# Column sums of attention moved from TensorE to GpSimd, ScalarE and adding DMAs, with scores in a ring of three bank pairs

## Chip, core and metric

One Trainium2 chip, one of its cores. The metric is the device time of one launch in microseconds (us). The compute engines of a core are TensorE (PE in the profile, its weight loads PEld), VectorE (DVE), ScalarE (ACT) and GpSimd (POOL); SyncE (SP) issues DMAs. Each works through its own instructions in order and waits on semaphores for the others. Matmuls write to PSUM, which has eight banks of 512 f32 columns in each of 128 partitions.

## The reference

x is 2048 tokens by 256. Sixteen attention heads of depth 128, then a feed-forward part with ternary weights; each adds its layer norm to x.

```python
qkv = einsum('bsh,hf->bsf', x, w_qkv)          # of layernorm(x)
scores = einsum('bhqd,bhkd->bhqk', q, k) / sqrt(D_HEAD)
probs = softmax(scores, axis=-1)
values = einsum('bhqk,bhkd->bhkd', probs, v)   # k is in both: probs summed over the queries, times v
out = einsum('bsf,fh->bsh', values, w_o)
x = x + layernorm(out)
x = x + layernorm(gelu(layernorm(x) @ w1q.T + b1) @ w2q.T + b2)   # w1q, w2q: each weight as -1, 0 or 1
```

Of the 2048 x 2048 probabilities of a head only the **column sums** are wanted: for each key the sum over all queries. Row k of the head's v is scaled by sum k.

## The kernel before

**Precision.** Operands are split into a rounded part `_hi` and a rest `_lo` in float32r, and each product is three matmuls (`product`, L468): hi x hi, hi x lo, lo x hi.

**Units.** A head is 16 units of 128 queries, numbered u or r. Per unit TensorE makes scores against all 2048 keys: four banks of 512 columns, three matmuls each. VectorE takes each bank's maximum (L926) and from the four the negated row maximum `negmax` (L930). ScalarE makes the exponentials bank by bank into `probs` (two unit buffers) and a row sum of each bank with them (L738). VectorE adds the four sums and takes the reciprocal `rinv` (L936, L938). Bank 0 of every other unit is the spare fifth bank; the scores of the other banks wait for the exponentials of the unit before.

**Column sums.** Nine units of a head go through TensorE (`sums_over_queries`, L525): four matmuls with `rinv` as the one-column weight and 512 probabilities each, into `ps_c`; the profile has each of these f32 matmuls twice. The seven units of `BY_POOL` (1, 3, ... 13) are multiplied by `rinv` on ScalarE into `weighted` (L750; for four of them GpSimd multiplies the last 512 of 2048 columns, L376), added up on GpSimd (L392), and their sum goes through TensorE once at the next head's start (L533). ScalarE copies the sums into `c_row`, TensorE turns them into columns (`turn_columns`, L558), VectorE copies `c_col`.

**Other products.** Between units TensorE computes, for this head and the next, q, k and v in four chunks each (six matmuls of 512 columns) and eight pieces y of the output (six of 256 columns). ScalarE makes `v_hi`; VectorE makes `q_hi`, `k_hi`, all `_lo` parts and adds y times `c_col` to `acc` (L952). GpSimd splits the weights and quantises w1 and w2 (L353 to L359), most of it in the last head.

**Order.** It is written out by hand: each engine has a `slot` (or `head`) function that names what comes behind which unit. Heads 0 to 15 follow one another, then a tail with the last head's output, norms and the feed-forward part.

## Time and profile before

| | us |
|---|---|
| median of 3 runs (lowest, highest) | 1419.97 (1419.51, 1420.83) |
| the profiled execution | 1421.37 |
| its span, first to last instruction | 1419.4 |
| busy: TensorE | 1376.0 (97%) |
| busy: VectorE | 1179.5 (83%) |
| busy: ScalarE | 984.0 (69%) |
| busy: GpSimd | 689.0 (49%) |
| scores of heads 1 to 14 | 100.70 to 1199.36 |

The granted TensorE clock was 0.997 of the full 2.4 GHz over the span. The engines' busy times overlap, so they don't add up to the span; a matmul's row reaches from its start to its modelled end, longer than its turn on the engine.

### The profile page before, as it was taken

What the parts mean: (1) busy time and instruction counts of PE and PEld (TensorE: products, weight loads), DVE (VectorE), ACT (ScalarE), POOL (GpSimd) and SP (SyncE); (2) the same over time, 40 slices, a digit from 0 to 9 for tenths busy, and PEclk for the clock granted to TensorE, in tenths of its full rate; (3) what the DMA queues carried; (4) which work ended last, traced back from release to release, by engine and by line L of the source; (5) the groups of instructions that cost most, each with busy time, mean ns of one, the idle gap of its engine ahead of it and who ended that gap; (6) DMA issues with size and microseconds to landing.
All of it is one profiled execution on the core that took longest, in us unless ns stands there. A gap on an engine that the chain in (4) does not pass through costs nothing.

```text
span 1419.4 us, 20895 instructions
## 1 busy us (share of the span) xinstructions
PE 1376.0 (97%) x7282; PEld 1008.3 (71%) x7282; DVE 1179.5 (83%) x2661; ACT 984.0 (69%) x2336; POOL 689.0 (49%) x354
## 2 busy tenths in 40 slices
PE   5999999999999999999999999999999999997998
PEld 4667767777767777676777777777767677665988
DVE  7988889888888888888888888888888888777873
ACT  2787767686777777776768778686777777553443
POOL 4363526264453626263544535261635457981443
PEclk9999999999999999999999999999999999999999
DMA  3100000000000000000000000000000000010001
GB/s 100 54 15 8 9 1 16 0 9 8 8 9 8 9 8 9 1 9 7 8 9 8 9 8 9 1 15 1 8 9 8 1 23 8 23 45 16 23 17 36
DMA packets 16008, 20.33 MB, mean 14 GB/s; under 512 B 1440, under 2 KB 11808, under 8 KB 15904
## 3 DMA queue, kind: packets, MB, share of 16 engines
q1 hardware_dynamic: 15904, 19.01, 4.3%
q8 instruction: 57, 0.93, 0.3%
q14 instruction: 47, 0.39, 0.1%
HBM read 16.91 MB, written 2.10 MB: 13 GB/s over the span
## 4 chain that ended last, share of the span: by engine, by line
PE 90%; DVE 5%; issue 2%; ACT 1%; POOL 1%; DMA 0%; POOLq 0%; DVEq 0%; ACTq 0%
PE ps_s L468 53%; PE ps_x L468 25%; PE ps_c L525 10%; DVE qmax L926 2%; PE ps_c L533 1%; PE ps_s L558 1%; DVE stats L837 1%; ACT probs L738 1%; DVE tmp L849 0%; DVE probs L849 0%; POOL rstd L306 0%; POOL hid_lo L443 0%; DMA acc<-in_x 0%; ACT weighted L750 0%; PE ps_s L492 0%
## 5 line engine op out<-in xcount | busy, mean ns | idle before, releaser
L738 ACT ACTIVATE probs<-ps_s,negmax 128x512 f32<-128x512 f32 x1024 | 690.8, 687 | 328.1 <-DVE negmax L930 320.2
L926 DVE TENSOR_REDUCE qmax<-ps_s 128x1 f32<-128x512 f32 x1024 | 690.3, 687 | 159.4 <-PE ps_s L468 157.0
L392 POOL TENSOR_TENSOR weighted_sum<-weighted,weighted_sum 128x2048 f32<-128x2048 f32 x90 | 415.0, 4611 | 406.7 <-ACT weighted L750 295.6
L468 PE MATMUL ps_s<-k_hi,q_hi 128*128 128x512 f32 x1024 | 419.8, 410 | 0.3
L468 PE MATMUL ps_s<-k_hi,q_lo 128*128 128x512 f32 x1024 | 401.3, 392 | 0.0
L468 PE MATMUL ps_s<-k_lo,q_hi 128*128 128x512 f32 x1024 | 400.0, 391 | 0.0
L468 PEld LDWEIGHTS ps_s<-k_hi,q_hi 128*128 128x128 f32 x1024 | 191.6, 187 | 187.6 <-ACT probs L738 80.1
L468 PEld LDWEIGHTS ps_s<-k_hi,q_lo 128*128 128x128 f32 x1024 | 192.2, 188 | 44.2
L468 PEld LDWEIGHTS ps_s<-k_lo,q_hi 128*128 128x128 f32 x1024 | 192.6, 188 | 27.3
L738 ACT ACTIVATION_READ_ACCUMULATOR probs<-ps_s,negmax 128x1 f32 x1024 | 207.3, 202 | 0.0
L525 PE MATMUL ps_c<-probs,rinv 128*1 128x512 f32 x1208 | 157.3, 592 | 5.8 <-DVE rinv L938 5.8
L750 ACT ACTIVATE weighted<-probs,rinv 128x2048 f32<-128x2048 f32 x90 | 162.1, 1801 | 0.0
L952 DVE SCALAR_TENSOR_TENSOR acc<-ps_x,c_col,acc 128x256 f32<-128x256 f32 x248 | 108.0, 477 | 1.4 <-PE ps_x L468 1.4
L376 POOL TENSOR_TENSOR weighted_sum<-probs,rinv 128x512 f32<-128x512 f32 x15 | 15.6, 1040 | 186.9 <-DVE rinv L938 186.9
L468 PE MATMUL ps_x<-xt_hi,wqk_hi 128*128 128x512 f32 x248 | 97.2, 392 | 0.0
L468 PE MATMUL ps_x<-xt_lo,wqk_hi 128*128 128x512 f32 x248 | 97.2, 392 | 0.0
L468 PE MATMUL ps_x<-xt_hi,wqk_lo 128*128 128x512 f32 x248 | 96.5, 389 | 0.0
L468 PE MATMUL ps_x<-wo_hi,v_hi 128*128 128x256 f32 x248 | 71.3, 287 | 3.3 <-DVE v_lo L959 3.0
L468 PE MATMUL ps_x<-wo_lo,v_hi 128*128 128x256 f32 x248 | 70.1, 283 | 0.0
L468 PE MATMUL ps_x<-wo_hi,v_lo 128*128 128x256 f32 x248 | 69.9, 282 | 0.0
L306 POOL TENSOR_TENSOR rstd<-var_eps,neg_half 128x4 f32<-128x4 f32 (+1 forms) x20 | 18.4, 921 | 88.3 <-DVE var_eps L846 88.3
L811 ACT ACTIVATE probs<-ps_s,b 128x256 f32<-128x256 f32 x64 | 26.7, 469 | 48.9 <-PE ps_s L468 48.9
(124 smaller groups left out, 1787.4 us busy)
## 6 DMA issues: line engine op xcount, KB each, us to landing
wqk_raw<-in_w_qk SPq DMA_DIRECT2D x16, 256.0 KB, 2.6
ffn_raw<-in_w SPq DMA_DIRECT2D x16, 256.0 KB, 3.0
acc<-in_x SPq DMA_DIRECT2D x4, 512.0 KB, 5.8
wv_raw<-in_w_v SPq DMA_DIRECT2D x16, 128.0 KB, 2.0
wo_raw<-in_w_o SPq DMA_DIRECT2D x16, 128.0 KB, 2.0
x_stage<-in_x SPq DMA_DIRECT2D x4, 512.0 KB, 4.7
out<-acc SPq DMA_DIRECT2D x8, 256.0 KB, 2.1
b<-in_b SPq DMA_DIRECT2D x1, 128.0 KB, 6.3
```

Source lines behind the costliest of these rows:

```text
L306: pool.tensor_tensor(rstd[:, tiles], var_eps[:, tiles], neg_half[:, 0:n], ALU.pow).then_inc(ln_rstd, 1)
L376: pool.tensor_tensor((weighted if i else weighted_sum)[:, ACT_KEYS:TOKENS], probs[:, u % 2, ACT_KEYS:TOKENS], rinv[:, u % 2:u % 2 + 1].bro ...
L392: pool.tensor_tensor(weighted_sum[:, :], weighted[:, :], weighted_sum[:, :], ALU.add).then_inc(weighted_added, 1)
L468: ins = pe.matmul(ps, a, b, start=first and i == 0, stop=last and i == n - 1)
L525: ins = pe.matmul(ps_c[32 * b:32 * b + 1, :], rinv[:, u % 2:u % 2 + 1], probs[:, u % 2, b * BANK:(b + 1) * BANK], start=u == 0, stop=stop)
L533: ins = pe.matmul(ps_c[32 * b:32 * b + 1, :], ones[:, 0:1], weighted_sum[:, b * BANK:(b + 1) * BANK], start=False, stop=True)
L558: ins = pe.matmul(ps_s[:, 0, 4 * s:4 * s + 4], c_row[:, s * P:(s + 1) * P], ident[:, 0:P:32], start=True, stop=True)
L738: act.activation(probs[:, r % 2, b * BANK:(b + 1) * BANK], ps_s[:, score_bank(r, b), :], ACT.Exp, bias=negmax[:, r % 2:r % 2 + 1], scale=1 ...
L750: act.activation((weighted if i else weighted_sum)[:, keys], probs[:, u % 2, keys], ACT.Copy, scale=rinv[:, u % 2:u % 2 + 1]).then_inc(wei ...
L811: act.activation(hidden[:, c % 2, f * CHUNK:(f + 1) * CHUNK], ps_s[:, f // 2, (f % 2) * CHUNK:(f % 2 + 1) * CHUNK], ACT.Gelu, bias=b1[:, f ...
L926: dve.tensor_reduce(qmax[:, r % 2, bank:bank + 1], ps_s[:, score_bank(r, bank), :], AX_X, ALU.max).then_inc(qmax_done, 1)
L952: ins = dve.scalar_tensor_tensor(out=acc[:, tile, :], in0=rows[:, s * HID:(s + 1) * HID], scalar=c_col[:, a, b:b + 1], in1=acc[:, tile, :] ...
```

## The change

- **Column sums.** Of a head's units 14 are now summed off TensorE. The even ones (`BY_ACT`, 0 to 12) are scaled by ScalarE in place and added on GpSimd into `pool_sum`; the odd ones (`BY_DMA`, 1 to 13) are scaled by GpSimd with a `tensor_scalar` and added by DMAs with an adding write (`accum_op`), issued from GpSimd, into `dma_sum`. TensorE sums units 14 and 15 and the two sum rows in one place, behind unit 3 of the next head (`column_sums`). In the last head units 8 to 15 are summed on TensorE.
- **Buffers.** `probs` has seven unit buffers instead of two, `rinv` eight slots. An exponential waits for the scaling, adding or summing of the unit seven before (`buffer_free`).
- **Scores** stand in a ring of three pairs of banks (`ring_pair`), and a pair waits for the exponentials of the pair three before; the sums and the turned columns take one place in the ring behind unit 3. An exponential covers a pair, 1024 columns. Row sums are made for two units at once.
- **Products** alternate between the two other banks (`product_bank`), at places written out in `others`, and each waits for the reader of the product two before. ScalarE makes `q_hi` and `k_hi`.
- **Weights.** Those of q and k are loaded and split apart. Quantised w1 and w2 are made piece by piece in heads 1 to 14, stored to DRAM and loaded again at the end.

The core of the diff:

```diff
-    BY_POOL = list(range(1, UNITS - 2, 2))
-    ADDS = len(BY_POOL) - 1
-    SHARED = [u for u in BY_POOL if u % 4 == 1]
-    ACT_KEYS = (BANKS - 1) * BANK
-    PE_SUMS = UNITS - len(BY_POOL) + 1
+    PAIR = 2 * BANK
+    PAIRS = 3
+    SUM_SLOT, TURN_SLOT = 3, 4
+    BUFS = 7
+    BY_ACT = [0, 2, 4, 6, 8, 10, 12]
+    BY_DMA = [1, 3, 5, 7, 9, 11, 13]
+    BY_PE = [14, 15]
+    BY_ACT_LAST = [0, 2, 4, 6]
+    BY_DMA_LAST = [1, 3, 5, 7]
+    BY_PE_LAST = list(range(8, UNITS))
+    SCALES = len(BY_ACT)
...
+    def ring_pair(r, j):
+        return (2 * r + j + (1 if r > SUM_SLOT else 0)) % PAIRS
+    SUM_PAIR = (2 * SUM_SLOT + 2) % PAIRS
+    def buffer(h, u):
+        return (UNITS * h + u) % BUFS
...
+    def product_before_in_bank(kind, h, i):
+        n = PRODUCT_NUMBER[kind, h, i]
+        if n < 2:
+            return None
+        return PRODUCTS[n - 2] if n <= LAST_QUERIES + 1 else PRODUCTS[n - 1]
...
+                if bank % 2 == 0:
+                    j = bank // 2
+                    if r == SUM_SLOT + 2 and j == 0 and h > 0:
+                        pe.wait_ge(c_col_done, h)
+                    else:
+                        need(pe, exp_done, 2 * UNITS * h + 2 * r + j - (1 if r == SUM_SLOT + 1 else 2))
...
+            def column_sums(h):
+                pe.wait_ge(exp_done, 2 * UNITS * (h + 1) + 2 * SUM_SLOT)
+                sum_unit(h, 14, sum_bank, True).then_inc(c_added, 1)
+                sum_unit(h, 15, sum_bank, False).then_inc(c_added, 1)
+                sum_pool_adds(h, sum_bank, False)
+                sum_dma_adds(h, sum_bank, False, True)
...
+            def others(h, r, bank):
+                inner, after = h > 0, h < LAST
+                if r == 0 and bank == 1:
+                    queries(h, 1)
+                if r == 1 and bank == 1 and after:
+                    keys(h + 1, 0)
+                if r == 2 and bank == 1 and inner:
+                    values(h - 1, 0)
+                if r == 3 and bank == 0 and after:
+                    keys(h + 1, 1)
+                if r == SUM_SLOT and bank == 3 and inner:
+                    column_sums(h - 1)
+                if r == TURN_SLOT and bank == 3 and inner:
                     turn_columns(h - 1)
...
+                if r == 4 and bank == 3:
+                    queries(h, 2)
+                if r == 6 and bank == 1 and inner:
+                    output(h - 1, 0)
+                    output(h - 1, 1)
+                if r == 6 and bank == 3 and inner:
+                    values(h - 1, 1)
+                if r == 7 and bank == 3 and after:
+                    keys(h + 1, 2)
+                if r == 8 and bank == 1 and inner:
+                    output(h - 1, 2)
+                if r == 9 and bank == 0 and inner:
+                    output(h - 1, 3)
+                if r == 10 and bank == 0:
+                    queries(h, 3)
+                if r == 11 and bank == 1 and inner:
+                    values(h - 1, 2)
+                if r == 12 and bank == 0 and after:
+                    keys(h + 1, 3)
+                if r == 12 and bank == 3:
+                    if inner:
+                        output(h - 1, 4)
...
+                if r == 14 and bank == 0 and after:
+                    queries(h + 1, 0)
+                if r == 14 and bank == 3 and inner:
+                    values(h - 1, 3)
+                if r == 15 and bank == 1 and inner:
+                    output(h - 1, 6)
+                if r == 15 and bank == 3 and inner and after:
+                    output(h - 1, 7)
...
-            def exp_unit(n, r):
-                act.wait_ge(max_ready, n + 1)
-                for b in (1, 2, 3, 0):
-                    act.activation(probs[:, r % 2, b * BANK:(b + 1) * BANK], ps_s[:, score_bank(r, b), :], ACT.Exp,
-                                   bias=negmax[:, r % 2:r % 2 + 1], scale=1.0,
-                                   accum_out=rowsum[:, r % 2, b:b + 1]).then_inc(exp_done, 1)
...
+            def exp_pair(h, r, j):
+                if j == 0:
+                    act.wait_ge(max_ready, UNITS * h + r + 1)
+                    buffer_free(h, r)
+                act.activation(probs[:, buffer(h, r), j * PAIR:(j + 1) * PAIR], score_pair(r, j), ACT.Exp,
+                               bias=negmax[:, r % 2:r % 2 + 1], scale=1.0,
+                               accum_out=rowsum[:, r % 4, j:j + 1]).then_inc(exp_done, 1)
+            def scale_unit(h, u):
+                act.wait_ge(rinv_ready, sums_of_pair(h, u))
+                if u == BY_ACT[0]:
+                    need(act, pool_sum_read, h)
+                rows = probs[:, buffer(h, u), :]
+                act.activation(rows if u else pool_sum[:, :], rows, ACT.Copy,
+                               scale=rinv[:, u % RING:u % RING + 1]).then_inc(act_scaled, 1)
...
+            def scale_unit(h, u):
+                i = BY_DMA.index(u)
+                pool.wait_ge(rinv_ready, sums_of_pair(h, u))
                 if i == 0:
-                    need(pool, c_added, PE_SUMS * h)
-                elif i > 1:
-                    pool.wait_ge(weighted_added, ADDS * h + (i - 1))
-                pool.tensor_tensor((weighted if i else weighted_sum)[:, ACT_KEYS:TOKENS], probs[:, u % 2, ACT_KEYS:TOKENS],
-                                   rinv[:, u % 2:u % 2 + 1].broadcast_to([P, TOKENS - ACT_KEYS]),
-                                   ALU.mult).then_inc(bank_weighted, 1)
...
+                    need(pool, dma_sum_read, h)
+                rows = probs[:, buffer(h, u), :]
+                pool.tensor_scalar(rows if i else dma_sum[:, :], rows, rinv[:, u % RING:u % RING + 1], 1.0,
+                                   ALU.mult, ALU.mult).then_inc(pool_scaled, 1)
+            def add_by_dma(h, u):
+                i = BY_DMA.index(u)
+                pool.wait_ge(pool_scaled, SCALES * h + i + 1)
+                if i > 1:
+                    pool.wait_ge(dma_added, 16 * (ADDS * h + i - 1))
+                pool.dma_start(dma_sum[:, :], probs[:, buffer(h, u), :], accum_op=ALU.add).then_inc(dma_added, 16)
+            def add_scaled(h, u):
+                i = BY_ACT.index(u)
+                pool.wait_ge(act_scaled, SCALES * h + i + 1)
+                need(pool, pool_added, ADDS * h + i - 1)
+                pool.tensor_tensor(pool_sum[:, :], probs[:, buffer(h, u), :], pool_sum[:, :], ALU.add).then_inc(pool_added, 1)
...
                 for r in range(UNITS):
...
+                    if r == 0:
+                        product("q", h, 1)
+                    if r == 1 and after:
+                        product("k", h + 1, 0)
+                    if r == 2 and inner:
+                        product("v", h - 1, 0)
+                    exp_pair(h, r, 0)
+                    if r == 6 and inner:
+                        product("v", h - 1, 1)
+                    if r == 11 and after:
+                        product("k", h + 1, 3)
+                    exp_pair(h, r, 1)
+                    if r == 3 and h == 0:
+                        scale_unit(h, 0)
+                    if r == 3 and inner:
+                        scale_unit(h, 0)
+                        copy_row(h - 1, sum_bank)
+                    if r == 3 and after:
+                        product("k", h + 1, 1)
+                    if r == 3:
+                        scale_unit(h, 2)
+                    if r == 4:
+                        product("q", h, 2)
+                    if r in (6, 8, 10, 12, 14) and r - 2 in by_act(h):
+                        scale_unit(h, r - 2)
+                    if r == 6 and after:
+                        product("k", h + 1, 2)
+                    if r == 9:
+                        product("q", h, 3)
+                    if r == 10 and inner:
+                        product("v", h - 1, 2)
+                    if r == 13 and after:
+                        product("q", h + 1, 0)
+                    if r == 13 and inner:
+                        product("v", h - 1, 3)
...
-            def row_sum(n, u):
-                dve.wait_ge(exp_done, BANKS * (n + 1))
-                dve.tensor_reduce(total[:, u % 2:u % 2 + 1], rowsum[:, u % 2, :], AX_X, ALU.add).then_inc(sum_step, 1)
-                dve.wait_ge(sum_step, n + 1)
-                dve.reciprocal(rinv[:, u % 2:u % 2 + 1], total[:, u % 2:u % 2 + 1]).then_inc(rinv_ready, 1)
...
+            def row_sums(h, u):
+                pairs = sums_of_pair(h, u)
+                dve.wait_ge(exp_done, 4 * pairs)
+                two = slice(u % 4, u % 4 + 2)
+                dve.tensor_reduce(total[:, two], rowsum[:, two, :], AX_X, ALU.add).then_inc(sum_step, 1)
+                dve.wait_ge(sum_step, pairs)
+                dve.reciprocal(rinv[:, u % RING:u % RING + 2], total[:, two]).then_inc(rinv_ready, 1)
...
+            sp.wait_ge(quantised_stored, 16 * (HEADS - 1))
+            sp.wait_ge(s_ready, BANKS * UNITS * LAST)
+            sp.dma_start(k_hi[:, 0, :].bitcast(F32), w_quantised[0][0]).then_inc(w1_loaded, 16)
+            sp.dma_start(k_lo[:, 0, :].bitcast(F32), w_quantised[0][1]).then_inc(w1_loaded, 16)
+            sp.wait_ge(c_added, len(BY_PE) * LAST + BY_PE_LAST.index(13) + 1)
+            sp.dma_start(w2_hi[:, :, :].bitcast(F32).rearrange("p f d -> p (f d)"), w_quantised[1][0]).then_inc(w2_loaded, 16)
+            sp.dma_start(w2_lo[:, :, :].bitcast(F32).rearrange("p f d -> p (f d)"), w_quantised[1][1]).then_inc(w2_loaded, 16)
```

**GpSimd** in head 1. Before (rows print line, operation, output, inputs and size), from its first unit on:

```order
L376 TENSOR_TENSOR weighted_sum<-probs,rinv 128x512
L392 TENSOR_TENSOR weighted_sum<-weighted,weighted_sum 128x2048
L312 TENSOR_TENSOR wv_hi<-wv_raw,ones 128x256
L314 TENSOR_TENSOR wv_lo<-wv_raw,wv_hi 128x256
L312 TENSOR_TENSOR wo_hi<-wo_raw,ones 128x256
L314 TENSOR_TENSOR wo_lo<-wo_raw,wo_hi 128x256
L376 TENSOR_TENSOR weighted<-probs,rinv 128x512
L392 TENSOR_TENSOR weighted_sum<-weighted,weighted_sum 128x2048 x2
```

Now, from the end of the head's quantising to the first addition, after which scaling, DMA and addition come again five times:

```order
L426 TENSOR_TENSOR quantised<-tmp,quantised 128x256
L428 DMA w_quantised<-quantised 128x2x256
L437 TENSOR_SCALAR dma_sum<-probs,rinv 128x2048
L437 TENSOR_SCALAR probs<-probs,rinv 128x2048
L445 DMA dma_sum<-probs 128x2048
L451 TENSOR_TENSOR pool_sum<-probs,pool_sum 128x2048
```

One addition per two units has become a scaling, the issue of an adding DMA and an addition; the splits now stand ahead of a head's units, with a piece of quantising.

**TensorE**, the first sums of a head. Before, behind head 1's unit 0:

```order
L468 MATMUL ps_x<-xt_lo,wqk_hi 128x512
L468 MATMUL ps_x<-xt_hi,wqk_lo 128x512
L525 MATMUL ps_c<-probs,rinv 1x512 x4
L533 MATMUL ps_c<-weighted_sum,ones 1x512 x4
L468 MATMUL ps_s<-k_hi,q_hi 128x512
L468 MATMUL ps_s<-k_lo,q_hi 128x512
```

Now, behind head 1's unit 3:

```order
L533 MATMUL ps_s<-k_lo,q_hi 128x512
L533 MATMUL ps_s<-k_hi,q_lo 128x512
L612 MATMUL ps_s<-probs,rinv 1x512 x8
L612 MATMUL ps_s<-pool_sum,ones 1x512 x4
L612 MATMUL ps_s<-dma_sum,ones 1x512 x4
L533 MATMUL ps_s<-k_hi,q_hi 128x512
```

All that is left of a head's column sums stands in one place, x8 being two units.

**ScalarE** about the start of a head's scalings. Before, in head 1:

```order
L738 ACTIVATE probs,rowsum<-ps_s,negmax 128x512 x8
L757 ACTIVATE c_row<-ps_c 128x512
L738 ACTIVATE probs,rowsum<-ps_s,negmax 128x512 x4
L763 ACTIVATE v_hi<-ps_x 128x512
L738 ACTIVATE probs,rowsum<-ps_s,negmax 128x512 x4
L750 ACTIVATE weighted_sum<-probs,rinv 128x1536
L738 ACTIVATE probs,rowsum<-ps_s,negmax 128x512 x8
L750 ACTIVATE weighted<-probs,rinv 128x2048
```

Now, from head 1's units 2 and 3:

```order
L875 ACTIVATE probs,rowsum<-ps_s,negmax 128x1024 x4
L884 ACTIVATE pool_sum<-probs,rinv 128x2048
L890 ACTIVATE c_row<-ps_s 128x512
L834 ACTIVATE k_hi<-ps_x 128x512
L884 ACTIVATE probs<-probs,rinv 128x2048
L875 ACTIVATE probs,rowsum<-ps_s,negmax 128x1024 x2
L838 ACTIVATE q_hi<-ps_x 128x512
```

Two scalings, the sums' copy and a copy of keys now stand between the exponentials of units 3 and 4.

## Rows read from the trace of the kernel before

**Rows 1.** Page: busy time of TensorE; the chain by line.
```profile
PE 1376.0 (97%) x7282; PEld 1008.3 (71%) x7282; DVE 1179.5 (83%) x2661; ACT 984.0 (69%) x2336; POOL 689.0 (49%) x354
...
PE ps_s L468 53%; PE ps_x L468 25%; PE ps_c L525 10%; DVE qmax L926 2%; PE ps_c L533 1%; PE ps_s L558 1%; DVE stats L837 1%; ACT probs L738 1%; DVE tmp L849 0%; DVE probs L849 0%; POOL rstd L306 0%; POOL hid_lo L443 0%; DMA acc<-in_x 0%; ACT weighted L750 0%; PE ps_s L492 0%
```

**Rows 2.** Stretches: length, each engine's busy us, clock, DMA share, GB/s.
```profile
444.69:523.23 78.54, 78.54 (x401) 56.50 (x400) 67.36 (x150) 58.60 (x140) 36.67 (x17) 1.00 0.02 8
30.77:100.70 69.93, 66.76 (x308) 43.51 (x306) 63.17 (x140) 54.14 (x129) 29.71 (x12) 1.00 0.11 35
1199.36:1279.14 79.78, 78.31 (x412) 50.97 (x413) 60.72 (x136) 46.57 (x133) 69.42 (x54) 1.00 0.10 31
```

**Rows 3.** Timeline, TensorE, head 6: start, length, instruction.
```profile
522.10 0.39 PE L468 MATMUL ps_x<-xt_hi,wv_hi 128*128 128x512 f32 x1
...
523.23 0.39 PE L468 MATMUL ps_x<-xt_hi,wv_lo 128*128 128x512 f32 x1
...
531.53 0.28 PE L468 MATMUL ps_x<-wo_hi,v_hi 128*128 128x256 f32 x1
...
532.12 0.28 PE L468 MATMUL ps_x<-wo_hi,v_lo 128*128 128x256 f32 x1
...
533.64 0.39 PE L468 MATMUL ps_s<-k_lo,q_hi 128*128 128x512 f32 x1
```

**Rows 4.** Timeline, TensorE, head 1: two units' sums, later the turn.
```profile
104.69 0.39 PE L468 MATMUL ps_x<-xt_hi,wqk_lo 128*128 128x512 f32 x1
...
107.17 0.40 PE L468 MATMUL ps_s<-k_lo,q_hi 128*128 128x512 f32 x1
...
118.91 0.39 PE L468 MATMUL ps_s<-k_hi,q_lo 128*128 128x512 f32 x1
...
120.15 0.28 PE L468 MATMUL ps_x<-wo_lo,v_hi 128*128 128x256 f32 x1
```

**Rows 5.** Timeline, four engines: from scores to the next scores.
```profile
525.09 0.39 PE L468 MATMUL ps_s<-k_hi,q_lo 128*128 128x512 f32 x1
...
525.52 2.75 DVE L926 TENSOR_REDUCE qmax<-ps_s 128x1 f32<-128x512 f32 x4 [0.84 <-PE ps_s L468]
...
528.50 0.69 ACT L738 ACTIVATE probs<-ps_s,negmax 128x512 f32<-128x512 f32 x1 [1.77 <-DVE negmax L930]
...
529.33 0.19 PEld L468 LDWEIGHTS ps_s<-k_hi,q_hi 128*128 128x128 f32 x1 [0.17 <-ACT probs L738]
```

**Rows 6.** Groups of instructions: busy us, mean ns, idle before.
```profile
L738 ACT ACTIVATE probs<-ps_s,negmax 128x512 f32<-128x512 f32 x1024 | 690.8, 687 | 328.1 <-DVE negmax L930 320.2
...
L750 ACT ACTIVATE weighted<-probs,rinv 128x2048 f32<-128x2048 f32 x45 | 90.8, 2017 | 0.0
...
L750 ACT ACTIVATE weighted<-probs,rinv 128x1536 f32<-128x1536 f32 x45 | 71.3, 1584 | 0.0
...
L763 ACT ACTIVATE v_hi<-ps_x 128x512 fp32r<-128x512 f32 x64 | 38.9, 608 | 16.7 <-PE ps_x L468 16.7
...
L895 DVE TENSOR_SCALAR q_hi<-ps_x 128x512 fp32r<-128x512 f32 x63 | 42.9, 680 | 0.0
```

**Rows 7.** The same groups on GpSimd.
```profile
L392 POOL TENSOR_TENSOR weighted_sum<-weighted,weighted_sum 128x2048 f32<-128x2048 f32 x90 | 415.0, 4611 | 406.7 <-ACT weighted L750 295.6 <-issue 110.9
...
L376 POOL TENSOR_TENSOR weighted<-probs,rinv 128x512 f32<-128x512 f32 x45 | 46.8, 1040 | 22.3 <-DVE rinv L938 21.6
...
L314 POOL TENSOR_TENSOR wqk_lo<-wqk_raw,wqk_hi 128x512 fp32r<-128x512 f32 x16 | 20.6, 1289 | 1.3
...
L353 POOL TENSOR_SCALAR tmp<-ffn_raw,half_scale 128x512 f32<-128x512 f32 x7 | 11.0, 1571 | 0.6
...
L358 POOL CAST k_hi<-tmp 128x512 fp32r<-128x512 f32 x4 | 2.4, 610 | 0.3
```

**Rows 8.** DMA issues: how many, KB each, us to landing.
```profile
wqk_raw<-in_w_qk SPq DMA_DIRECT2D x16, 256.0 KB, 2.6
...
x_stage<-in_x SPq DMA_DIRECT2D x4, 512.0 KB, 4.7
```

764 lines of the change are left out of this document (431 added, 333 removed).

## The prediction

> **What bounds the kernel now.** I read the page first. TensorE is busy for 97% of the span and its lines make some 90% of the chain that ended last; a tenth of the chain is one line, L525, the column sums [rows 1]. The busy share alone proves little, since a matmul's row is longer than its turn. So I took one head from GpSimd's first addition to the next (444.69 to 523.23), by stretches: 78.54 us, in which TensorE is busy throughout, VectorE for 67.4, ScalarE for 58.6, GpSimd for 36.7 [rows 2]. Then what TensorE's instructions cost in turn, from the starts of neighbours. Five 512-column matmuls start in 1.13 us, so one takes 0.226; five 256-column ones in 0.59, so 0.118. From the start of the last output matmul to that of the second score matmul behind one unit's sums are 1.52 us; less 0.118 and 0.226 a unit's column sums cost 1.18 [rows 3]. Two units in a row cost 2.48 - 0.45 = 2.03, so a second one costs 0.85. The turn of the columns costs 1.24 - 0.226 - 0.118 = 0.90 [rows 4].
>
> A head is then: 192 score and 72 projection matmuls (264 x 0.226 = 59.7), 48 of the output (5.7), eight single sums and a double one (8 x 1.18 + 2.03 = 11.5), the turn (0.9). The sum is 77.8 of 78.54 us. TensorE has no slack in a head, and whatever is taken from it comes off the time until something else is late.
>
> **What TensorE loses.** The after-kernel has one group of four unit sums per head (units 14, 15, `pool_sum`, `dma_sum`) behind unit 3: 1.18 + 3 x 0.85 = 3.7 in place of 11.5. TensorE's floor is 59.7 + 5.7 + 3.7 + 0.9 = 70.0 us per head.
>
> **What VectorE loses.** `q_hi` and `k_hi` go to ScalarE, 8 x 0.68 us [rows 6]: 67.4 - 5.4 = 62.0 us, and the row sums made by twos take a little more off. It isn't the bound over a head, but it is within a unit: four bank maxima take 2.75 and the step to ScalarE 0.23 [rows 5], so a unit with two further operations of 0.68 needs 4.3.
>
> **What ScalarE does.** An exponential of 512 columns is 687 ns long and takes 690.8 / 1024 = 0.67 us in turn; 512 more columns cost 2017 - 1584 = 433 ns by the copies of 2048 and 1536 [rows 6]. A pair is then 1.12 long and takes 1.10 in turn, a unit 2.2 instead of 2.7: 16 x 0.5 = 8 less. Eight more copies from PSUM at 0.608 and the four scalings that grow from 1536 to 2048 columns add 4.9 + 1.7. So 58.6 - 8 + 6.6 = 57 us in all.
>
> **The new wait: the ring of three pairs.** A unit's second pair needs the exponentials of the first pair of the unit before. Once round this loop, from rows of the kernel before: six matmuls 5 x 0.226 + 0.39 = 1.52 to the last result, 0.04 to VectorE, 0.69 for the last maximum, 0.23 to ScalarE, 0.83 from an exponential's start to TensorE's release (528.50 to 529.33) plus 0.43 for the longer one, 0.09 to the first matmul [rows 5]. That is 3.83 us per unit. TensorE's work between two second pairs is 12 x 0.226 = 2.72 and the product put there, mostly 4.08, at least 3.4 in one unit (8 to 9). So the ring alone costs about 0.4 us per head. What else is late, unit by unit: ScalarE has 4.08 - 2.2 = 1.9 us per unit to spare, and behind unit 6 it gets 3.2 (scaling 2.02, v_hi and k_hi), behind unit 10 2.6. The surplus over what those intervals give enters the loop, 0.65 + 0.55. Ahead of unit 14's exponentials stands the copy of `v_hi`, whose product TensorE issues only behind unit 14's scores: ready 2.9 us after the second pair starts, copied at 3.55, where the exponential could start at 2.5; the loop is 4.9 there against 4.8 of TensorE's own work, 0.1. VectorE's crowded units 6 and 7 (two products and two row updates in each direction) cost 0.1 to 0.2 more, and small waits for banks I put at 0.3. In all 70.0 + 0.4 + 1.2 + 0.1 + 0.2 + 0.3 = 72.2 us per head. Behind unit 3 ScalarE has 5.3 us of other work, but TensorE's 3.7 us of sums cover it; without them it would cost 3.
>
> **What GpSimd gets, where nothing of before shows the price.** Per head six additions at 4.61 = 27.7 [rows 7], and the splits and the quantising, 15 operations on 256 columns; at 512 such take 0.6 to 1.6 us, so half the width 0.77 on average, 11.5. New are seven scalings of 2048 columns, s each, and the issue of seven DMAs, d each. For s the rows give bounds. The addition grows from 1.29 us at 512 columns to 4.61 at 2048, by 3.6; with the same growth a one-input cast (0.61) gives 2.2, the product with a broadcast column (1.04), which before used for this very scaling, 3.7, and the comparison, also a TENSOR_SCALAR, 5.6 [rows 7]. I take 2.2 to 3.7, say 3: the comparison has to make a 1.0 out of a truth value, a multiplication doesn't. For d no row is near; an issue is part of the time to landing, and 256 KB landed 2.6 us after theirs [rows 8]: d lies between 0 and 2.6, I take 1. GpSimd then has 7 x (3 + 1) + 39.2 = 67.2 us, under 72.2: hidden, and it stays hidden while s + d is under 4.7. The units' buffers aren't the limit: seven buffers leave five to six units (20 us) between a row sum and the reuse.
>
> The Trainium skill (GPSIMD Engine Reference, section 3.1 Elementwise) gives 1.03 cycles per element for loops of up to two operations, which would be an s of 1.8 us and 59 us for GpSimd. The sum stays as it is.
>
> **The adding DMAs.** Each is 1 MB from SBUF into SBUF, D us long, and GpSimd waits for it before it issues the next, so the seven-unit chain takes at least 6 D. It may start when the row sum of unit 3 is there: 2.72 + 3.7 us from unit 3's second pair to unit 4's, and 3 more to the third maximum of unit 4, 9.4. The first is issued a scaling and an issue later, at 13.4, and all must be in when TensorE sums behind unit 3 of the next head, at 72.2 + 1.4. So D may be (73.6 - 13.4) / 6 = 10.0 us. Rows: 256 and 512 KB landed in 2.6 and 4.7 us [rows 8]. 1 MB takes no less than 4.7, with 2.1 per further 256 KB 8.9, and if reading the second operand counts in full up to 17.8. I take 8.9, to which the rows are nearest: hidden, with little room.
>
> **Ends of the kernel.** Head 0 takes 69.93 us, TensorE busy for 66.8 [rows 2]. Its nine column sums go, then the loop binds: eight intervals of 4.08 and eight of 3.83 make 63.3, and unit 4's first pair, which takes a place out of turn, and ScalarE's work behind unit 3 add 2.5: 66, 4 less. Head 15 takes 79.78; 17 unit sums become 9 inside it and products for a next head are absent as before: 70.5, 9.3 less. Behind it stand four sums after the last row sum where one stood: 3 x 0.85 = 2.5 more. The loads of the quantised weights and of x behind them (3 MB) have some 18 us until they are wanted, and stay hidden.
>
> **The sum.** Heads 1 to 14 go from 1098.7 us (100.70 to 1199.36) to 14 x 72.2 = 1010.8, 87.9 less. With 4 + 9.3 - 2.5 that is 98.7 us off the profiled execution's 1421.4, 1322.7. The median of the runs is 1.4 lower: 1321 us.
>
> **Rivals.**
> GpSimd binds mildly, s + d of 4.7 to 5.8: each 0.1 us is 0.7 per head, 10 us in all, so 1321 to 1400. For: three unknown prices on one in-order engine with 5 us of room. Against: the cast row and the 36.7 us that it is busy now.
> GpSimd scales at the comparison's rate, s = 5.6, d = 1: 7 x 6.6 + 39.2 = 85.4 per head, 13.2 above the forecast's; 1321 + 14 x 13.2 = 1506, slower than before. The place is the row scaling in each pair of units; the sign turns at 79.2 per head, s + d = 5.7. ScalarE would then be seen waiting for `dma_added` and `pool_added`.
> The adding DMA reads its destination too and takes twice the copy's time. With D = 12: 13.4 + 72 - 1.4 = 84 per head, 1321 + 14 x 11.8 = 1486; with D = 17.8 far more. The sign turns at D = 11.2. For: two operands have to come in. Against: the four `x_stage` loads of 512 KB come in pieces of 1 KB and from outside SBUF, the adding one in rows of 8 KB, which may be the quicker. The Trainium skill (Collectives: The Full Stack, section The bandwidth ceiling) says that an adding DMA is limited by its two source reads, which speaks for this rival.
> TensorE stays at its floor, the stalls of the ring all filled: 14 x 2.2 less, 1290.
> The change doesn't do what it says, the sums' matmuls staying: the order shows them gone, 1 in 100 at most.
>
> **Chances.** Forecast with its neighbourhood (1298 to 1345, per head 70.5 to 74): 0.55. GpSimd or the DMAs bind mildly, 1345 to 1400: 0.20. Slower through the scaling 0.10, through the DMAs 0.08. Under 1298: 0.05. No change: 0.02. So faster by over 0.2% 0.80, within 0.2% (2.8 us, about what runs of this kernel can tell from none) 0.02, slower 0.18. The range 1298 to 1400 holds 0.75 to 0.8.
>
> **What would show it.** Right: heads 72 us apart, ps_s from L612 (sums) under 5% of the chain, the GpSimd scaling's row at 2.2 to 3.7 us, DMAs landing in under 10, waits of exponentials for `negmax`, not for DMAs. Wrong: an exponential or a sum matmul released by a DMA or by GpSimd, a head above 74, VectorE's wait for `v_hi` or `k_hi` growing to microseconds.

## The result and the profile after

The changed kernel takes **1319.05 us** (median of 4 runs, 1317.66 to 1321.38) where the kernel before takes 1419.93: a ratio of 0.929, 95% interval 0.9274 to 0.9306. The forecast was 1321 in a range of 1298 to 1400. The rows below are from a profiled execution with a span of 1317.0 us (its time 1318.77).

The page of the changed kernel: busy times, DMA queue, chain by engine and by line, then the costliest groups of the new work (busy us, mean ns of one, idle before and its releaser).

```profile
PE 1262.3 (96%) x6514; PEld 1009.8 (77%) x6514; DVE 1061.7 (81%) x2281; ACT 948.4 (72%) x1439; POOL 967.0 (73%) x588
...
q0 software_dynamic: 14656, 101.72, 37.7%
...
PE 84%; DVE 8%; issue 3%; ACT 3%; POOL 1%; DMA 0%; POOLq 0%; DVEq 0%
PE ps_s L533 52%; PE ps_x L533 26%; PE ps_s L612 4%; DVE qmax L1065 3%; ACT probs L875 1%; DVE stats L984 1%; DVE v_lo L1035 1%; PE ps_s L666 1%; ACT v_hi L844 1%; PE ps_x L612 1%; POOL rstd L373 0%; DVE tmp L996 0%; DVE probs L996 0%; DVE acc L1093 0%; POOL hid_lo L508 0%
...
L875 ACT ACTIVATE probs<-ps_s,negmax 128x1024 f32<-128x1024 f32 x512 | 567.4, 1115 | 229.0 <-DVE negmax L1069 228.1
L451 POOL TENSOR_TENSOR pool_sum<-probs,pool_sum 128x2048 f32<-128x2048 f32 x93 | 437.7, 4706 | 28.4 <-ACT probs L884 28.3
...
L437 POOL TENSOR_SCALAR probs<-probs,rinv 128x2048 f32<-128x2048 f32 x93 | 186.7, 2008 | 87.7 <-DVE rinv L1079 87.7
...
L445 POOL DMA_DIRECT2D dma_sum<-probs x93 | 82.1, 883 | 31.9 <-POOL probs L437 26.2
...
dma_sum<-probs POOLq DMA_DIRECT2D x93, 1024.0 KB, 7.0
```

Column sums were a tenth of the chain [rows 1]; L612 is now 5%. The three unknown prices are all here: GpSimd's scaling 2.01 us, the DMA's issue 0.88, the adding DMA 7.0 us to landing. GpSimd waits 87.7 us for row sums, so it has room. ScalarE's exponentials wait for `negmax` (228.1 us), not for DMAs, as the forecast had it.

The stretches of a head (from the score matmul behind one group of sums to the next), of head 0 and of head 15, which answer to [rows 2]: length, each engine's busy us, clock, DMA share, GB/s.

```profile
476.67:548.45 71.78, 71.52 (x357) 56.58 (x353) 59.77 (x125) 56.18 (x85) 58.19 (x35) 1.00 0.48 101
30.04:98.10 68.06, 58.05 (x244) 44.33 (x242) 56.48 (x115) 50.63 (x76) 45.35 (x23) 1.00 0.52 114
1102.19:1174.80 72.61, 69.31 (x350) 50.15 (x348) 56.17 (x120) 48.53 (x77) 32.16 (x16) 1.00 0.38 88
```

The instructions on `dma_sum` by TensorE: minimum, median and maximum ns, first and last start. From the first group to the fifteenth are 14 heads: (1121.3 - 117.1 - 0.4 within the last group) / 14 = **71.70 us a head**. Head periods of the experiments below are worked out from the same row.

```profile
L612 PE MATMUL ps_s<-dma_sum,ones x120: 592/592/593, 117.1 to 1121.3; 128*1 128x512 f32 x120
```

TensorE's timeline behind unit 3 of head 7, the new group of four sums:

```profile
544.59 0.39 PE L533 MATMUL ps_s<-k_hi,q_lo 128*128 128x512 f32 x1
544.90 1.90 PE L612 MATMUL ps_s<-probs,rinv 128*1 128x512 f32 x16
546.62 1.04 PE L612 MATMUL ps_s<-pool_sum,ones 128*1 128x512 f32 x8
547.48 1.04 PE L612 MATMUL ps_s<-dma_sum,ones 128*1 128x512 f32 x8
548.45 0.50 PE L533 MATMUL ps_s<-k_hi,q_hi 128*128 128x512 f32 x1
```

From 544.59 to 548.45 less one score matmul are 3.63 us for four units, where eight single sums and a double one cost 11.5 [rows 3, 4].

Where TensorE still loses time was read from neighbouring starts over four heads: 1.8 to 2.0 us a head beyond 0.227 us per 512-column and 0.1165 per 256-column matmul, with the first matmul behind each stall, which takes about 0.1 longer, counted in. The larger pieces are the same in each: 0.37 at unit 9's second pair, 0.25 at unit 12's and 0.37 ahead of output product 6. The last, on three engines:

```profile
524.09 0.60 ACT L844 ACTIVATE v_hi<-ps_x 128x512 fp32r<-128x512 f32 x1 [1.56 <-PE ps_x L533]
524.58 1.11 ACT L875 ACTIVATE probs<-ps_s,negmax 128x1024 f32<-128x1024 f32 x1
524.72 0.69 DVE L1035 TENSOR_TENSOR v_lo<-ps_x,v_hi 128x512 fp32r<-128x512 f32 x1 [0.51 <-ACT v_hi L844]
...
525.55 0.36 PE L533 MATMUL ps_x<-wo_hi,v_hi 128*128 128x256 f32 x1
```

ScalarE waits 1.56 us for the last v product ahead of unit 14's exponential, VectorE for the copy, and TensorE's output product starts 0.53 us after the score matmul ahead of it (525.02) instead of 0.23.

### The profile page after: what moved, and what is told of

The parts are those of the page before. It is cut to its first block, busy times and chain, and to the rows that moved or that the text cites. A ratio compares the mean times of both kernels' runs of the same rounds, so it can differ in the third digit from the quotient of the medians.

```text
span 1317.0 us, 18497 instructions
## 1 busy us (share of the span) xinstructions
PE 1262.3 (96%) x6514; PEld 1009.8 (77%) x6514; DVE 1061.7 (81%) x2281; ACT 948.4 (72%) x1439; POOL 967.0 (73%) x588
## 4 chain that ended last, share of the span: by engine, by line
PE 84%; DVE 8%; issue 3%; ACT 3%; POOL 1%; DMA 0%; POOLq 0%; DVEq 0%
PE ps_s L533 52%; PE ps_x L533 26%; PE ps_s L612 4%; DVE qmax L1065 3%; ACT probs L875 1%; DVE stats L984 1%; DVE v_lo L1035 1%; PE ps_s L666 1%; ACT v_hi L844 1%; PE ps_x L612 1%; POOL rstd L373 0%; DVE tmp L996 0%; DVE probs L996 0%; DVE acc L1093 0%; POOL hid_lo L508 0%
## 5 line engine op out<-in xcount | busy, mean ns | idle before, releaser
L875 ACT ACTIVATE probs<-ps_s,negmax 128x1024 f32<-128x1024 f32 x512 | 567.4, 1115 | 229.0 <-DVE negmax L1069 228.1
L451 POOL TENSOR_TENSOR pool_sum<-probs,pool_sum 128x2048 f32<-128x2048 f32 x93 | 437.7, 4706 | 28.4 <-ACT probs L884 28.3
L533 PEld LDWEIGHTS ps_s<-k_hi,q_hi 128*128 128x128 f32 x1024 | 192.2, 188 | 87.0 <-ACT probs L875 44.9
L437 POOL TENSOR_SCALAR probs<-probs,rinv 128x2048 f32<-128x2048 f32 x93 | 186.7, 2008 | 87.7 <-DVE rinv L1079 87.7
L884 ACT ACTIVATE probs<-probs,rinv 128x2048 f32<-128x2048 f32 x93 | 186.8, 2009 | 0.9 <-DVE rinv L1079 0.5
L445 POOL DMA_DIRECT2D dma_sum<-probs x93 | 82.1, 883 | 31.9 <-POOL probs L437 26.2
L875 ACT ACTIVATION_READ_ACCUMULATOR probs<-ps_s,negmax 128x1 f32 x512 | 102.5, 200 | 0.0
L437 POOL TENSOR_SCALAR dma_sum<-probs,rinv 128x2048 f32<-128x2048 f32 x16 | 31.9, 1994 | 58.3 <-PE ps_s L612 49.2
L844 ACT ACTIVATE v_hi<-ps_x 128x512 fp32r<-128x512 f32 x64 | 37.9, 593 | 38.9 <-PE ps_x L533 38.9
L958 ACT ACTIVATE hidden<-ps_s,b 128x256 f32<-128x256 f32 x64 | 26.7, 468 | 50.2 <-PE ps_s L533 50.2
L533 PEld LDWEIGHTS ps_x<-wo_hi,v_hi 128*128 128x128 f32 x248 | 47.0, 189 | 17.9 <-issue 7.5
```

What stands on the lines that cost most here:

```text
L437: pool.tensor_scalar(rows if i else dma_sum[:, :], rows, rinv[:, u % RING:u % RING + 1], 1.0, ALU.mult, ALU.mult).then_inc(pool_scaled, 1)
L445: pool.dma_start(dma_sum[:, :], probs[:, buffer(h, u), :], accum_op=ALU.add).then_inc(dma_added, 16)
L451: pool.tensor_tensor(pool_sum[:, :], probs[:, buffer(h, u), :], pool_sum[:, :], ALU.add).then_inc(pool_added, 1)
L533: ins = pe.matmul(ps, a, b, start=first and i == 0, stop=last and i == n - 1)
L844: act.activation(v_hi[:, c % 2, :], src, ACT.Copy).then_inc(v_hi_done, 1)
L875: act.activation(probs[:, buffer(h, r), j * PAIR:(j + 1) * PAIR], score_pair(r, j), ACT.Exp, bias=negmax[:, r % 2:r % 2 + 1], scale=1.0, a ...
```

## Experiments

All are edits of the changed kernel; `...` marks lines left out. Times are medians, and each run has a median of the kernel before beside it (1419.9 to 1421.1); ratios are to that kernel, so the changed kernel's own is 0.929.

**1. Is a column sum worth its own time?**

```diff
+                for _ in range(4):
+                    sum_unit(h, 14, sum_bank, True, True)
                 sum_unit(h, 14, sum_bank, True).then_inc(c_added, 1)
```

> In the group of column sums behind unit 3, unit 14 is summed four times more, each time from a cleared bank, so the result is the same. In the trace of the changed kernel a further unit sum in that group takes 0.86 us (the two of units 14 and 15 take 1.72, from 544.90 to 546.62), and the group stands in 15 heads. My theory, that TensorE has no slack there and a column sum is worth its own time: 15 x 4 x 0.86 = 51.6 us more, 1370.5 us, and heads of 75.2 us instead of 71.77. The rival: TensorE's sums lie beside ScalarE's 5.3 us of scaling and copying behind the same unit, so a part of each is hidden; then 25 us more or less, with a wait of TensorE somewhere in units 4 and 5 of the changed kernel that has gone. The trace shows no such wait to fill, so I hold to 51.6.

1372.3 us (0.966, 0.9648 to 0.9677), heads of 75.20. That is 3.50 a head for four sums, 0.87 each, and 53.3 us in all. A sum added here costs its time in full: TensorE has no slack in the head. That a sum taken away gives its time back doesn't follow from it; run 2 tries that.

**2. Take the sums away.** First by matmuls:

```diff
-                for b in range(BANKS):
+                for b in range(1 if bank is sum_bank else BANKS):
```

> Left out: three of the four matmuls of each of the four sums behind unit 3 (only the first 512 columns are summed there, so the column sums of the others are wrong). TensorE's own work falls by 12 matmuls, about 2.6 us per head. The prediction said that TensorE's sums cover ScalarE's work behind unit 3 (scaling 2.0, the copies of c_row and k_hi 0.6 each, scaling 2.0: 548.12 to 553.1 in the trace of the changed kernel) and that it would cost 3 us without them. By that theory unit 4's first exponential starts no earlier than now after unit 3's (7.2 us), unit 5's second score pair waits for it, and the kernel gains at most 0.5 us per head: 1311 to 1319. The rival, TensorE alone sets the time here too: 15 x 2.6 = 39 us less, 1280.

1319.64 us: nothing gained, and not for the reason of either theory. The same place in TensorE's timeline, with a quarter of the matmuls (x2 for x8):

```profile
546.11 1.88 PE L612 MATMUL ps_s<-probs,rinv 128*1 128x512 f32 x4
547.83 1.02 PE L612 MATMUL ps_s<-pool_sum,ones 128*1 128x512 f32 x2
548.68 1.02 PE L612 MATMUL ps_s<-dma_sum,ones 128*1 128x512 f32 x2
549.64 0.50 PE L533 MATMUL ps_s<-k_hi,q_hi 128*128 128x512 f32 x1
```

One one-column matmul takes the 0.86 us that four take. The four write to rows 0, 32, 64 and 96 of the bank. Since the time of one is all but gone at 4 columns (below), it isn't a fixed price of the group: the four run beside each other. The run removed no time, so it says nothing on the cover. The second try narrows them:

```diff
-                    ins = pe.matmul(bank[32 * b:32 * b + 1, :], column, rows[:, b * BANK:(b + 1) * BANK],
+                    ins = pe.matmul(bank[32 * b:32 * b + 1, 0:n], column, rows[:, b * BANK:b * BANK + n],
```

> Left out: in the group of four sums behind unit 3 all columns but the first four of each 512 (the matmuls stay, 4 columns wide instead of 512; the column sums are wrong). This repeats the test that failed to take time away: with one matmul of four left, each sum still took 0.86 us, so four one-column matmuls onto different rows of the bank cost what one costs. Now the width goes and with it some 3.0 of the 3.5 us. The prediction said that these sums cover ScalarE's 5.3 us of scaling and copying behind unit 3. By that theory unit 4's first exponential can't come earlier than the end of that work, 7.2 us behind unit 3's, and the gain is 0.3 to 0.7 us per head: 1309 to 1316. The rival, TensorE's own time alone: 15 x 3 = 45 us less, 1274.

1317.84 us, 1.2 less than the changed kernel's where 3.4 us of work went from each head; a head still takes 71.6 us. The gain is below the 3 to 10 us expected, and far from the rival's 45. TensorE's timeline:

```profile
543.12 0.26 PE L613 MATMUL ps_s<-probs,rinv 128*1 128x4 f32 x16
543.23 0.21 PE L613 MATMUL ps_s<-pool_sum,ones 128*1 128x4 f32 x8
543.27 0.21 PE L613 MATMUL ps_s<-dma_sum,ones 128*1 128x4 f32 x8
545.41 0.80 PE L533 MATMUL ps_s<-k_hi,q_hi 128*128 128x512 f32 x1 [1.92 <-ACT probs L876]
546.00 0.63 PE L533 MATMUL ps_s<-k_lo,q_hi 128*128 128x512 f32 x1
546.43 0.63 PE L533 MATMUL ps_s<-k_hi,q_lo 128*128 128x512 f32 x1
...
553.47 0.39 PE L533 MATMUL ps_s<-k_hi,q_hi 128*128 128x512 f32 x1
```

ScalarE's, the first exponentials of units 3 and 4 (it has no gap between them):

```profile
544.15 1.11 ACT L876 ACTIVATE probs<-ps_s,negmax 128x1024 f32<-128x1024 f32 x1 [1.78 <-DVE negmax L1070]
...
551.43 1.12 ACT L876 ACTIVATE probs<-ps_s,negmax 128x1024 f32<-128x1024 f32 x1
```

and two stretches of it (the third number from the end is the granted clock):

```profile
543.30:545.40 2.10, 0.19 (x30) 0.08 (x13) 0.78 (x2) 1.25 (x3) 2.06 (x2) 0.99 0.35 125
545.40:549.50 4.10, 4.09 (x11) 3.30 (x12) 1.78 (x5) 4.05 (x6) 0.79 (x2) 0.59 0.00 0
```

The sums do cover something, of about the size forecast (3 us), but what TensorE meets first isn't what the prediction named. It waits for `probs`: unit 4's first pair needs unit 3's first exponential, since one pair of the ring is lent to the sums. After 2.1 us almost idle the granted clock is 0.59 over the next 4.1 us, with matmuls 0.43 apart instead of 0.227, which is the 1.2 GHz level for nine of them: 1.8 us more. Wait and clock together give back nearly all that was removed.

The prediction's own wait, for what ScalarE does behind unit 3, stands close behind and isn't refuted. Unit 4's first exponential starts 7.28 us behind unit 3's, as the expectation had it, and unit 5's second pair, which needs it, starts at 553.47. Unit 4's first pair started 1.26 us behind the start of the exponential that released it (544.15 to 545.41). With the same 1.26 unit 5's second pair could have started at 552.7. So, as an estimate, TensorE could have come 0.8 us sooner there, and no more, before it had waited for ScalarE.

**3. What is the adding DMA made of?**

```diff
-                pool.dma_start(dma_sum[:, :], probs[:, buffer(h, u), :], accum_op=ALU.add).then_inc(dma_added, 16)
+                pool.dma_start(dma_sum[:, :], probs[:, buffer(h, u), :]).then_inc(dma_added, 16)
```

> Left out: the adding. The DMAs of scaled units onto dma_sum copy instead of adding, so dma_sum is the last unit alone. The adding ones of 1 MB land 7.0 us after their issue (median). If an adding DMA has to read what it adds to and pays for it, as my rival with the doubled time had it, the copy should land in well under 7, 4 to 5 us. If the 7.0 is what 1 MB out of SBUF into SBUF costs in any case (256 KB rows of the kernel before take 2.6, 512 KB 4.7), the copy takes 7.0 too. I expect 5.5 to 7.0, since the share of the 16 engines that the adding queue has, 37.7% of 1317 us over 93 DMAs, is 5.3 us each, and some of it may be the second read. The kernel's time stays at 1319 within 2 us either way, since nobody waits for these DMAs (3.2 us of GpSimd's waits in all).

1318.46 us, no change. From its page, the queue and the landing:

```profile
q0 software_dynamic: 14656, 101.72, 20.2%
...
dma_sum<-probs POOLq DMA_DIRECT2D x93, 1024.0 KB, 4.6
```

The same bytes land in 4.6 instead of 7.0 us, and take 0.202 x 1319.7 / 93 = 2.9 us of the 16 engines instead of 5.3. Adding costs 1.5 times the copy's time to landing and 1.9 times its time on the engines. The rival with the doubled cost was right that adding is dearer, and nearly right on the factor for the engines. It did not decide, since the copy under it costs 4.6 and not the 8.9 that rows of 256 and 512 KB gave. The Trainium skill (Collectives: The Full Stack, section The bandwidth ceiling) says of the adding transfers of a reduce-scatter that they pay for a second source read; the 1.9 on the engines agrees, the 1.5 to landing is less.

**4. How long may the DMA be?** Ahead of each adding DMA another of 2 MB:

```diff
+                pool.dma_start(spill, probs[:, buffer(h, u), :].unsqueeze(1).broadcast_to([P, 2, TOKENS])).then_inc(dma_added, 16)
```

> Ahead of each adding DMA GpSimd issues another that writes the same scaled unit twice (2 MB) to memory that nobody reads, and each wait for an adding DMA waits for that too. The adding DMA takes 5.3 us of all 16 engines' time by its queue's share, the copying one 2.9 per MB, so I expect D, the adding one's landing, to go from 7.0 to 12 to 13 us. The chain of a head in the trace of the changed kernel: 4.7 us from GpSimd's first scaling to the first issue, six times D, 1.2 to the end of its sum. That is 71.8 for D = 11.0, and the sign turns (78.5) at 12.1. So with D = 12.5 heads of 80.9 us and 1319 + 14 x 9.1 = 1447: slower than before by 2%, with GpSimd waiting for DMAs. The rival: the engines take turns finely enough that the first DMA hardly slows the second (D up to 9), and the time stays at 1319 to 1325.

1574.07 us (1.107, 1.1057 to 1.109), heads of 88.3, slower than before. The expectation had 1447 and heads of 80.9 at D = 12.5. D was 11.7, and for that its sum gives 4.7 + 6 x 11.7 + 1.2 = 76.1, still faster than before: the sum is 12 us short, and its sign came out only because D was guessed too long. GpSimd's timeline over the end of a head:

```profile
558.86 1.00 POOL L447 DMA_DIRECT2D dma_sum<-probs  x1
...
573.52 1.00 POOL L447 DMA_DIRECT2D dma_sum<-probs  x1
574.12 4.95 POOL L453 TENSOR_TENSOR pool_sum<-probs,pool_sum 128x2048 f32<-128x2048 f32 x1
...
591.25 1.99 POOL L438 TENSOR_SCALAR dma_sum<-probs,rinv 128x2048 f32<-128x2048 f32 x1
593.22 1.98 POOL L438 TENSOR_SCALAR probs<-probs,rinv 128x2048 f32<-128x2048 f32 x1
...
596.12 1.04 POOL L447 DMA_DIRECT2D dma_sum<-probs  x1
```

The wait for a DMA stands in GpSimd's own order, between a scaling and the next issue. Five links from issue to issue take 12.4 to 14.7 us (67 in all), and between the last issue of one head and the first of the next GpSimd still has its addition, the splits, the quantising and two scalings, 22.6 us. The last DMA has long landed by then. So this head is 5 links and GpSimd's own 22.6, 89.3 us, not 6 D and the sums.

**5. GpSimd's price.** As a product of two tensors, then three times over:

```diff
-                pool.tensor_scalar(rows if i else dma_sum[:, :], rows, rinv[:, u % RING:u % RING + 1], 1.0,
-                                   ALU.mult, ALU.mult).then_inc(pool_scaled, 1)
+                pool.tensor_tensor(rows if i else dma_sum[:, :], rows,
+                                   rinv[:, u % RING:u % RING + 1].broadcast_to([P, TOKENS]), ALU.mult).then_inc(pool_scaled, 1)
```

> GpSimd's scaling is written as a product of two tensors, the second being the inverse row sum read again for every column, in place of the form with a scalar for each partition (2.01 us). The prediction had 3.7 us for this form, from the row of the kernel before for the same form at 512 columns, 1.04, and the growth of the additions. Then GpSimd's busy time per head goes from 58.2 by 7 x 1.7 to 70.1 us, and with the 0.3 us between a scaling and its DMA's issue and its two or three waits for row sums it stands at or a little over the 71.8 of TensorE's head. So 1319 to 1340: GpSimd begins to bind. The rival, one more input costs nothing where the input is a broadcast column: 2.0 us and 1319. The other rival, as slow as an addition, 4.6: 58.2 + 7 x 2.6 + 2.1 = 78.5 per head, 1319 + 14 x 6.7 = 1413.

1334.85 us (0.940, 0.9385 to 0.9416), heads of 72.40; head 0 is 6.5 us later at its end (123.6 for 117.1).

```profile
L451 POOL TENSOR_TENSOR pool_sum<-probs,pool_sum 128x2048 f32<-128x2048 f32 x93 | 457.5, 4920 | 0.0
L437 POOL TENSOR_TENSOR probs<-probs,rinv 128x2048 f32<-128x2048 f32 x93 | 357.4, 3843 | 8.6 <-DVE rinv L1079 8.6
```

s = 3.84, its waits for row sums fell from 87.7 to 8.6 us, and GpSimd binds, mildly. The prediction's sum gives 7 x (3.84 + 0.88) + 39.2 = 72.2 for it.

```diff
+                for k in range(2):
+                    pool.tensor_scalar(rows, rows, 1.0, 1.0, ALU.mult, ALU.mult).then_inc(pool_passed, 1)
+                    passes[0] += 1
+                    pool.wait_ge(pool_passed, passes[0])
```

> GpSimd scales each of its units three times, first twice by 1.0, so that a scaling costs s = 6.0 and two short waits for its own result, a little over the comparison's rate that the prediction's second rival had (s = 5.6, 1506 us, slower than before). With the scaling at 3.84 us GpSimd took 9.37 us per pair of units and a head 72.4; with 2.2 + 0.5 more per scaling a head takes 72.4 + 7 x 2.7 = 91, and the kernel 1335 + 14 x 18.9 = 1600 (1570 to 1620). By the prediction's own sum, 7 x (6.4 + 1) + 39.2 = 91.0 against its head of 72.2, it is 1319 + 14 x 19 = 1585. Rival: ring, buffers and DMAs absorb part of it, since the units' buffers leave 20 us: under 1500. They can't hold for 14 heads.

1576.66 us (1.109, 1.1071 to 1.1108), heads of 89.6 where the prediction's sum gave 91.0. Slower than before, as this rival had it. Here ScalarE waits for `pool_sum`, which holds a unit's buffer:

```profile
ACT probs L882 <- POOL pool_sum L458: 263.8, 77, 7.5
```

**6. Exponentials by banks again.**

```diff
-                act.activation(probs[:, buffer(h, r), j * PAIR:(j + 1) * PAIR], score_pair(r, j), ACT.Exp,
...
+                for b in (2 * j, 2 * j + 1):
+                    ins = act.activation(probs[:, buffer(h, r), b * BANK:(b + 1) * BANK], score_bank(r, b), ACT.Exp,
...
```

> Undone from the change: an exponential over a pair of banks becomes two over one bank each, as before, in the ring of pairs (a pair is released behind its second one). ScalarE needs 0.67 us in turn for one, so 2.7 instead of 2.2 per unit: 8 us per head more, 56 to 64 of 71.8, still under TensorE over a head. But by the prediction's count it has 4.08 us per unit and, from unit 4 to 14, a scaling of 2.0 in every second unit and 0.6 for most products: 2 x 2.7 + 2.0 + 1.2 = 8.6 us per two units against 8.2 of TensorE's. So ScalarE, and with it the ring (a loop of 3.83 + 0.23), binds there: about 0.4 us per two units and the surpluses behind units 6 and 10 each 0.5 larger, 3 us per head, 1361 (1345 to 1375). Rival: only averages count, ScalarE at 64 of 72 us hides it, 1319 to 1325.

1369.38 us (0.9635, 0.9621 to 0.965), heads of 74.81: 3.1 more, where the count per two units had 3. ScalarE's mean load is only 85% (127.3 of 150.0 us). A bank in turn takes 0.66 (520.51 to 521.18), so four take 2.65. Two units of head 6 on ScalarE, from one wait for `negmax` to the next:

```profile
519.84 0.69 ACT L876 ACTIVATE probs<-ps_s,negmax 128x512 f32<-128x512 f32 x1 [1.35 <-DVE negmax L1071]
...
520.51 0.68 ACT L876 ACTIVATE probs<-ps_s,negmax 128x512 f32<-128x512 f32 x1
...
521.18 0.68 ACT L876 ACTIVATE probs<-ps_s,negmax 128x512 f32<-128x512 f32 x1
...
522.50 2.01 ACT L886 ACTIVATE probs<-probs,rinv 128x2048 f32<-128x2048 f32 x1
524.40 0.69 ACT L876 ACTIVATE probs<-ps_s,negmax 128x512 f32<-128x512 f32 x1
...
528.52 0.69 ACT L876 ACTIVATE probs<-ps_s,negmax 128x512 f32<-128x512 f32 x1 [0.84 <-DVE negmax L1071]
```

They take 8.68 us where the expectation had 8.6 of work for ScalarE, but 0.84 of them are a wait for maxima. So ScalarE isn't full even here. What binds is the ring: the second unit's exponentials start late behind the scaling, and TensorE's next scores wait for them (its weight loads 88.2 us in all, 44.9 in the changed kernel).

Of the 101 us that the change brings, some 50 hang on this one part. No run takes the ring, the seven buffers, the copies moved to ScalarE or the moved quantising back alone, so their shares stay open.

**7. Remove stalls, and one sum more.** The last v product's copy between unit 14's exponentials:

```diff
...
+                    if r == 14 and inner:
+                        product("v", h - 1, 3)
                     exp_pair(h, r, 1)
...
-                    if r == 13 and inner:
-                        product("v", h - 1, 3)
...
```

> In each head ScalarE's copy of the last v product goes from ahead of unit 14's exponentials to between them, VectorE's v_lo behind the first maximum of unit 15, and the output product 6 from behind bank 1 of unit 15 to behind bank 3. In the trace of the changed kernel that copy comes at 524.09, unit 14's first exponential 0.9 us later than its maximum allows, and TensorE loses 0.30 + 0.07 us waiting for v_lo ahead of output 6. Theory: this loss goes and nothing else becomes late: 14 x 0.37 = 5 us less, 1314. Rival: in a ring of three pairs the loss moves to the next pair (output 6 and 7 together leave unit 15's second pair 2.72 us of work behind unit 14's second, under the loop of 3.8): then 14 x 0.7 us more, 1329.

1311.42 us (0.9227, 0.9213 to 0.924; expected 1314), heads of 71.31, 0.39 less; 5.5 of the 7.6 us are that, the rest lies outside the 14 heads. The rival, that the stall moves on, didn't happen here. Then with three more such moves (output product 2, v product 2, k product 3) and a seventh adding DMA, which spares TensorE the sum of `pool_sum`:

```diff
+            def merge_sums(h):
+                pool.wait_ge(pool_added, ADDS * (h + 1))
+                pool.wait_ge(dma_added, 16 * (DMAS * (h + 1) - 1))
+                pool.dma_start(dma_sum[:, :], pool_sum[:, :], accum_op=ALU.add).then_inc(dma_added, 16)
```

> A version that should beat both. The move of the last v product as in the run before; output product 2 from behind bank 1 of unit 8 to behind bank 3, so that 4.1 instead of 3.4 us of TensorE's work lie between the second pairs of units 8 and 9; the copies of v product 2 and k product 3 one exponential later each; and pool_sum is added to dma_sum by a seventh adding DMA, which GpSimd issues after it has split the next head's query weights, so TensorE sums three instead of four tensors behind unit 3. By the trace of the changed kernel: 0.37 + 0.37 + 0.25 of stalls and 0.86 of sums go, 1.85 us per head, so heads of 69.9 and 1319 - 14 x 1.85 = 1293. Rival: the seventh DMA lands too late (issued about 534, landing at 541 to 542, wanted by ScalarE at 548 and by TensorE at 546.6, so 5 us of room), or the stalls move to other units: 1300 to 1319.

1309.52 us, 16 above the expectation: the rival. At unit 8's second pair a stall appeared, 0.63 us ahead of the first matmul and 0.10 behind it, and in two heads TensorE waited for the merging DMA, once because GpSimd had waited 8.3 us for a DMA that ran beside the loads of the quantised weights:

```profile
1104.63 0.86 POOL L451 DMA_DIRECT2D dma_sum<-pool_sum  x1 [8.33 <-DMA dma_sum<-probs]
...
1111.60 1.04 PE L620 MATMUL ps_s<-dma_sum,ones 128*1 128x512 f32 x8 [2.38 <-DMA dma_sum<-pool_sum]
```

Both repaired, the first by moving k product 2 as well, the second by merging in heads 0 and 2 to 13 only:

> The last version with two repairs. Its one stall left inside a head, 0.63 us at unit 8's second pair, waits for unit 7's exponential, which ScalarE starts late since it stands behind the copy of k product 2 (its product is issued only behind unit 7's scores): that copy goes between unit 7's exponentials, VectorE's k_lo behind unit 8's first maximum. And pool_sum is merged by DMA only in heads 0 and 2 to 13: in heads 1 and 14 the merging DMA was late (TensorE waited 2.0 and 3.3 us for it), in head 14 since the unit's DMA before it took 14 us beside the loads of the quantised weights. Theory: heads of 70.83 - 0.6 = 70.2 us, 13 merged heads, and the 5.3 us of waits gone: 1309.5 - 14 x 0.6 - 5 + 2 x 0.9 = 1298. Rival: the ring moves the stall on once more, to unit 9 or 12: 1303 to 1307.

**1304.72 us** (0.918, 0.9166 to 0.9193), heads of 70.71: the fastest version, 14 us under the changed kernel. The expectation was 1298, and its rival had 1303 to 1307: the stalls moved on once more. The four product moves other than the v one left 0.25 at unit 8's and 0.24 at unit 9's second pair. Are they worth anything?

> Only the move of the last v product and the merging DMA of heads 0 and 2 to 13, without the moves of output 2, v product 2, k products 2 and 3. It tells what these moves were worth in the version of 1304.7 us (heads of 70.63). With the v move alone a head took 71.32. Merging takes 0.86 of sums away, and costs back what the turn of the columns waits for its row, 0.2 to 0.3 in that version. If the other moves gave nothing (their two stalls, 0.37 and 0.25, were replaced by 0.25 and 0.24 at the neighbouring units): heads of 71.32 - 0.86 + 0.3 = 70.76, 1305 to 1308. If they removed their 0.6 us: heads of 71.2, 1313. If they did harm: under 1303.

1306.62 us (0.9201, 0.9188 to 0.9213), heads of 70.94: by the first case of the three. The four moves traded 0.37 + 0.25 us of stall for 0.25 + 0.24 and are worth 0.2 us a head at most; the two intervals overlap. Merging took 0.86 us of sums away and shortened the head by 0.37 (71.31 to 70.94), since 0.3 came back at the turn of the columns; the other 0.2 isn't traced. So below the changed kernel's four sums, less comes off the head than is taken from TensorE.

## Why the prediction was right, and where not

The profiled execution became 102.6 us shorter (1421.4 to 1318.8); the forecast had 98.7. The time and the head came out near the forecast, but several terms were off and made up for each other. Point by point:

- **TensorE bounds the head and what is taken from it comes off until something else is late.** Held. Sums went from 11.5 to 3.63 us (forecast 3.7) and the head from 78.5 to 71.7 (72.2); the rest of the 7.9 is the stalls below. Run 1 shows the slope for added sums, 0.87 each. Downward it ends about here: of 3.4 us that run 2 removed, a head gave back 0.1.
- **Stalls, 2.2 us per head.** Measured 1.8 to 2.0, partly by other shares. Unit 8 to 9 0.37 (0.4); behind unit 10 0.25 instead of 0.55; behind unit 6 nothing instead of 0.65, since output product 2 stood ahead of unit 8's second pair and covered it: it came up, 0.73 in all, when run 7 moved that product. The v product cost 0.37 instead of 0.1, and by another way: not through the ring but through `v_lo` and the output product. That the shares made up for each other is luck.
- **The scaling, s.** The mis-sized term: 3 with bounds of 2.2 to 3.7, measured 2.01, below the low bound. The growth of a two-input addition was put on a one-input form, which has less; on the two-input form it fitted, 3.84 where the same working gave 3.7 (run 5). The estimate of 1.8 us from the Trainium skill (GPSIMD Engine Reference, section 3.1 Elementwise) was nearer. The condition s + d < 4.7 held: at 4.72 (run 5) GpSimd bound at 72.4 a head. d was 0.88 against 1.
- **The adding DMA, D.** 8.9 forecast, 7.0 measured, hidden. The rows of 256 and 512 KB came from outside SBUF and in small pieces, as the prediction itself remarked; a copy of 1 MB within SBUF lands in 4.6. Which of the two made them dear no run separates. The changed kernel's four loads of 1 MB of quantised weights from DRAM landed in 4.7, 5.9, 6.9 and 13.0, so growth by the KB alone, 2.1 us per 256 KB, doesn't hold outside SBUF either. The price beyond which it binds, 10 to 11, was worked out as a chain of DMAs alone; run 4 shows GpSimd's own order in it, so a too long D costs more than forecast (88.3 a head at D = 11.7, where the rival's sum gives 82.2).
- **ScalarE behind unit 3.** Cover of the size forecast, 3, but not by the wait named: the ring's wait for unit 3's own exponential (1.9) and the clock (1.8) come first. ScalarE's work would by the estimate of run 2 have bound 0.8 us later, so that the size fits is in part luck.
- **Loop of 3.83 us in the ring.** Held. In head 0 two units in a row have no product, and their second pairs start 3.89 and 3.86 us behind the one before:

```profile
55.03 0.50 PE L533 MATMUL ps_s<-k_hi,q_hi 128*128 128x512 f32 x1 [0.75 <-ACT probs L875]
...
58.92 0.50 PE L533 MATMUL ps_s<-k_hi,q_hi 128*128 128x512 f32 x1 [0.83 <-ACT probs L875]
...
62.78 0.50 PE L533 MATMUL ps_s<-k_hi,q_hi 128*128 128x512 f32 x1 [0.83 <-ACT probs L875]
```

- **Ends.** Head 0 took 68.06, not 66, and head 15 72.6, not 70.5: the intervals without a product were counted in head 0 but not in head 15, where units 1 and 3 lost 1.0 each, unit 8 0.8, and an output product 1.0 waiting for `acc`. Where head 0's other 2 us come from stays open. Behind head 15 lie 142.2 us where 140.3 were; forecast +2.5. The kernel's start, with the keys split first, was 0.7 us quicker, which wasn't counted. Sum: -0.7 - 1.9 - 94.6 - 7.2 + 1.9 = -102.5.

Both dear rivals would have turned the sign: slower than before at three scalings of 2.0 in place of one, where the prediction had s = 5.6, and at D = 11.7, where it had 11.2 as the turning point.

## What to carry to other kernels

If one engine's busy time plus known gaps makes up a period, price what you take from it in full, then build the loop of each resource that replaces it and look at intervals, not means: ScalarE, busy for 85%, made TensorE wait in run 6. When work moves to an in-order engine, count its queue: a wait for a DMA there costs whatever stands behind it. Before removing matmuls to save time, see whether they run beside each other.

## What was not expected of the hardware

- Four f32 matmuls of a one-column weight and 512 columns, onto rows 0, 32, 64 and 96, take what one takes, 0.86 us (run 2). The Trainium skill (TensorE: Matmul & The Clock Gate, section Part 3: Packing small matmuls) tells of small matmuls in different tiles of the array running at once; this agrees.
- GpSimd multiplies 2048 columns by a scalar of each partition in 2.01 us; with the same factor as a broadcast tensor in 3.84; it adds two tensors in 4.6. Rows of 4.9 are those whose first 0.3 us lie under the end of a DMA's issue.
- An adding DMA of 1 MB within SBUF lands in 7.0 us, the copying one in 4.6; its issue takes GpSimd 0.88 us against 0.60.
- TensorE almost idle for 2.1 us was followed by 4.1 us at a granted clock of 0.59; that about doubled the price of the stall (1.9 us of wait, 1.8 of slower matmuls; run 2).
